# Edge stores placed before a dense pass, registers loaded at an earlier step boundary, and an inverse square root in ten operations, in a graph network kernel

### What is the reference?

```python
msg_base = relu(edge_attr @ W1.T + b1) @ W2.T + b2
for _ in range(4):
    msg = msg_base * h[j]                              # j = dst
    agg = segment_sum(msg, i, num_segments=N)          # i = src
    h = gru_cell(agg, h, W_ih, b_ih, W_hh, b_hh)
...
x = layernorm(x + h)        # (x - mean) / sqrt(var + 1e-5)
```

### Which lines change?

All 49 stores of x[target] are issued before the loop of the first dense pass, where 46 were and three were in its first three ticks. The 25 register loads that the waits of the scatter use are executed at the boundary between the first and the second step, ahead of that boundary's waits, where they were at the last boundary, behind its waits. The inverse square root starts from a scaled integer guess, takes one second-order step with fitted constants and one third-order step, ten operations where there were thirteen with three Newton steps; `newton_b` runs all of them in one tick (before: seven and six in two ticks), its scaling moves to one tick earlier, and the dense pass's schedule ends after 12 instead of 13 ticks.

```diff
--- before.py
+++ after.py
@@ -47,8 +47,7 @@
 B_REST = (N - (B_TILES - 1) * 512) // 4
 LO = A_TILES * 8
 
-NEWTON = 3
-NEWTON_OPS = 4 + 3 * NEWTON
+NEWTON_OPS = 10
 GALL = GROUPS * STEPS
 PAIRS = (GROUPS + 1) // 2
 
@@ -58,7 +57,7 @@
 NOL = 4
 ROW_AT = 12
 ROW_STEP = 43
-XI_BEFORE = 46
+XI_BEFORE = GROUPS
 PAUSE = 8
 NORM_AT = 402
 
@@ -129,14 +128,13 @@
         src_node = sb("src_node", [P, TILES], I32)
         src_row = sb("src_row", [P, TILES], I32)
         var = sb("var", [P, 32])
-        vhalf = sb("vhalf", [P, 16])
         rstd = sb("rstd", [P, 16])
         nt1 = sb("nt1", [P, 16])
         nt2 = sb("nt2", [P, 16])
-        newton_b_tiles = (vhalf, rstd, nt1, nt2)
+        newton_b_tiles = (rstd, nt1, nt2)
         var_s = sb("var_s", [P, 16])
-        newton_s_tiles = tuple(sb(f"newton_s{i}", [P, 16]) for i in range(4))
-        rstd_s = newton_s_tiles[1]
+        newton_s_tiles = tuple(sb(f"newton_s{i}", [P, 16]) for i in range(3))
+        rstd_s = newton_s_tiles[0]
         need = sb("need", [P, GROUPS], I32)
 
 
@@ -349,7 +347,7 @@
 
             return TICK[tick] if 0 <= tick < len(TICK) else None
 
-        DENSE_TICKS = ND + 13
+        DENSE_TICKS = ND + 12
         TICKS = max(len(TICK) + 4, DENSE_TICKS, NORM_AT + 3 * PAIRS + 1)
 
         def center_at(tick):
@@ -552,7 +550,7 @@
                 if 4 <= tick < NB + 4:
                     store_dense(tick - 4)
 
-                q, due = divmod(tick - 13 - NB, 4)
+                q, due = divmod(tick - 12 - NB, 4)
                 if 0 <= q < B_TILES // 4 and due == 0:
                     if q >= 1:
                         for m in range(4 * (q - 1), 4 * q):
@@ -624,6 +622,10 @@
                 pool.wait_ge(S[f"xm_stored{b}"], 16 * (A_TILES // 2))
             for G in range(GALL):
                 t, g = G // GROUPS, G % GROUPS
+                if g == 0 and t == 1:
+                    pool.wait_ge(S["need_set"], 1)
+                    stored_by = [pool.value_load(need[P - 1:P, pair_groups(p)[-1]:pair_groups(p)[-1] + 1], min_val=1, max_val=B_TILES)
+                                 for p in range(PAIRS)]
                 if g == 0 and t >= 1:
                     for b in range(2):
                         pool.wait_ge(S[f"hc_stored{b}"], 16 * len(range(b, t * GROUPS, 2)))
@@ -637,9 +639,6 @@
                     if t == 3:
                         for b in range(NYB):
                             pool.wait_ge(d_stored[b], 16 * len(range(b, NB, NYB)))
-                        pool.wait_ge(S["need_set"], 1)
-                        stored_by = [pool.value_load(need[P - 1:P, pair_groups(p)[-1]:pair_groups(p)[-1] + 1], min_val=1, max_val=B_TILES)
-                                     for p in range(PAIRS)]
                 if G >= 3:
                     pool.wait_ge(S["msg_ready"], G - 2)
                 for u in range(GT):
@@ -1418,24 +1417,29 @@
 
             def newton(n, step_sem, done, full, stats, v, tiles, w):
 
-                hf, r, a, b = (q[:, 0:w] for q in tiles)
+
+                r, a, b = (q[:, 0:w] for q in tiles)
                 if n == 0:
                     dve.wait_ge(full, stats)
                     ins = TS(v, v, 1.0 / HID, EPS, ALU.mult, ALU.add)
                 else:
                     dve.wait_ge(step_sem, done + n)
                 if n == 1:
-                    ins = TS(hf, v, -0.5, None, ALU.mult)
+                    ins = TS(r.bitcast(I32), v.bitcast(I32), -0.5, float(0x5F1FFFF9), ALU.mult, ALU.add)
                 elif n == 2:
-                    ins = TS(a.bitcast(I32), v.bitcast(I32), 1, None, ALU.logical_shift_right)
-                elif n == 3:
-                    ins = TS(r.bitcast(I32), a.bitcast(I32), -1.0, float(0x5F3759DF), ALU.mult, ALU.add)
-                elif n > 3 and n % 3 == 1:
+                    ins = STT(out=a, in0=r, scalar=-0.703952253, in1=r, op0=ALU.mult, op1=ALU.mult)
+                elif n == 5:
                     ins = TT(a, r, r, ALU.mult)
-                elif n > 3 and n % 3 == 2:
-                    ins = TT(b, a, hf, ALU.mult)
-                elif n > 3:
-                    ins = STT(out=r, in0=b, scalar=1.5, in1=r, op0=ALU.add, op1=ALU.mult)
+                elif n == 3 or n == 6:
+                    ins = TT(b, a, v, ALU.mult)
+                elif n == 4:
+                    ins = STT(out=r, in0=b, scalar=0.703952253 * 2.38924456, in1=r, op0=ALU.add, op1=ALU.mult)
+                elif n == 7:
+                    ins = TS(a, b, 0.375, -1.25, ALU.mult, ALU.add)
+                elif n == 8:
+                    ins = TT(b, a, b, ALU.mult)
+                elif n == 9:
+                    ins = STT(out=r, in0=b, scalar=1.875, in1=r, op0=ALU.add, op1=ALU.mult)
                 ins.then_inc(step_sem, 1)
 
             def var_b(c):
@@ -1443,8 +1447,8 @@
                 nc.vector.tensor_reduce(var[:, c // 4 % 2 * 16 + c % 4 * 4:c // 4 % 2 * 16 + c % 4 * 4 + 4],
                                         v3(sq_b[(NB + c) % 2], 4), AX_X, ALU.add).then_inc(S["b_var"], 1)
 
-            def newton_b(q, ops):
-                for n in ops:
+            def newton_b(q):
+                for n in range(NEWTON_OPS):
                     newton(n, S["b_newton"], q * NEWTON_OPS, S["b_var"], 4 * q + 4, var[:, q % 2 * 16:q % 2 * 16 + 16], newton_b_tiles, 16)
 
             def scale_b(c):
@@ -1460,12 +1464,10 @@
                 if c >= 9 and (c - 9) // 4 < B_TILES // 4:
                     q, i = (c - 9) // 4, (c - 9) % 4
                     if i == 0:
-                        newton_b(q, range(0, 7))
-                    elif i == 1:
-                        newton_b(q, range(7, NEWTON_OPS))
-                    else:
-                        scale_b(4 * q + 2 * (i - 2))
-                        scale_b(4 * q + 2 * (i - 2) + 1)
+                        newton_b(q)
+                    elif i < 3:
+                        scale_b(4 * q + 2 * (i - 1))
+                        scale_b(4 * q + 2 * (i - 1) + 1)
 
 
             def y_of(g):
@@ -1528,7 +1530,7 @@
                     s_add(last2)
                 if last is not None:
                     s_rhn(last)
-                if NB <= tick < ND + 13:
+                if NB <= tick < ND + 12:
                     norm_b(tick - NB)
                 if tick >= NORM_AT:
                     norm_s(tick)
```

### What does the profiler show before the change?

How to read it: one execution, slowest core, us unless ns; L and a number is a source line. 1 busy time by engine, 2 the same in 40 slices (tenths; PEclk the granted TensorE clock), 3 DMA queues, 4 the chain that set the end, 5 groups by cost and what they waited for, 6 DMA issues and landing times. The chain is left out here.

```text
span 3942.9 us, 59584 instructions
## 1 busy us (share of the span) xinstructions
PE 3183.9 (81%) x15098; PEld 2238.9 (57%) x15249; DVE 3301.2 (84%) x8321; ACT 2251.9 (57%) x5147; POOL 2829.8 (72%) x2757
## 2 busy tenths in 40 slices
PE   5679749999978888888888888889799998766663
PEld 3432224444457666666666666667677776554552
DVE  7899927777779888888888888888799999989983
ACT  2210038888856666666666666666666666444442
POOL 7777737777667777577777577776576666777775
PEclk8779979999989999999999999999999999878786
DMA  7963597888856666556556555556455444333331
GB/s 99 126 83 48 71 146 230 243 242 236 236 134 150 145 143 140 139 143 149 146 145 145 133 146 146 145 145 153 117 132 130 130 131 132 99 111 112 109 103 55
DMA packets 714044, 548.80 MB, mean 139 GB/s; under 512 B 434422, under 2 KB 590673, under 8 KB 713711
## 3 DMA queue, kind: packets, MB, share of 16 engines
q1 hardware_dynamic: 625903, 444.35, 45.3%
q0 software_dynamic: 87808, 100.64, 13.1%
HBM read 328.56 MB, written 218.81 MB: 139 GB/s over the span
## 5 line engine op out<-in xcount | busy, mean ns | idle before, releaser
L594 POOL DMA_INDIRECT early<-table,src_row x1176 | 1226.5, 1043 | 514.6 <-issue 421.1
L804 PE MATMUL psum<-gate_w,early 128*128 128x256 f32 x3136 | 753.6, 384 | 0.0
L821 PE MATMUL psum<-dense,gate_pair 128*128 128x256 f32 x1960 | 544.6, 402 | 169.4 <-ACT dense L966 169.4
L804 PEld LDWEIGHTS psum<-gate_w,early 128*128 128x128 f32 x3136 | 575.7, 194 | 64.5
L594 POOL DMA_INDIRECT early<-xm,src_node x392 | 418.1, 1067 | 151.0 <-issue 118.9
L821 PEld LDWEIGHTS psum<-dense,gate_pair 128*128 128x128 f32 x1960 | 365.3, 195 | 278.0 <-ACT dense L966 235.5
L1357 DVE TENSOR_TENSOR_SCAN early<-early,psum 64x512 f32<-64x512 f32 x392 | 496.3, 1266 | 29.1 <-PE psum L790 26.8
L660 POOL DMA_INDIRECT out_dram<-msgb,rep_idx x392 | 413.3, 1054 | 147.9 <-issue 128.1
L594 POOL DMA_INDIRECT early<-edge_rows,edge_idx x392 | 379.0, 967 | 173.6 <-issue 159.2
L828 PE MATMUL psum<-dense,gate_pair 128*128 128x256 f32 x980 | 338.2, 429 | 202.6 <-DVE dense L1401 199.0
L594 POOL DMA_INDIRECT msgb<-x_dram,early x392 | 388.3, 991 | 119.4 <-issue 119.1
(11 more groups left out here) (193 smaller groups left out, 6859.6 us busy)
## 6 DMA issues: line engine op xcount, KB each, us to landing
dense<-table SPq DMA_DIRECT2D x487, 128.0 KB
early<-run_mask SPq DMA_DIRECT2D x196, 256.0 KB
table<-early SPq DMA_DIRECT2D x147, 256.0 KB, 2.2
early<-table SPq DMA_DIRECT2D x147, 256.0 KB, 4.5
table<-dense SPq DMA_DIRECT2D x146, 256.0 KB, 3.6
table<-dense SPq DMA_DIRECT2D x292, 128.0 KB
xm<-dense SPq DMA_DIRECT2D x98, 260.0 KB, 4.6
early<-slot_x SPq DMA_DIRECT2D x98, 256.0 KB, 3.8
```

The lines of the kernel that those rows point to most:

```text
L594: pool.indirect_dma_start(out=o, out_offset=None, in_=rows, in_offset=bass.IndirectOffsetOnAxis(ap=idx, axis=0)).then_inc(s, 16)
L804: mm = nc.tensor.matmul(slot_gates[k % 2][:, u, :], X[k % 2][:, u * P:(u + 1) * P], gate_w[:, :], start=False, stop=(u == 3), skip_group_c ...
L821: mm = nc.tensor.matmul(bank[5][:, g * BW:(g + 1) * BW], gate_pair[:, g * P:(g + 1) * P], hTb[m % 3], start=True, stop=True)
```

### How long did it take before?

| what | before |
|---|---|
| time, median of 3 (lowest to highest) | 3936.54 us (3934.62 to 3939.66) |
| profiled execution: its own time | 3944.74 us |
| profiled execution: span in the trace | 3942.9 us |
| VectorE (DVE) busy | 3301.2 us (84%) |
| TensorE (PE) busy | 3183.9 us (81%) |
| GpSimd (POOL) busy | 2829.8 us (72%) |
| ScalarE (ACT) busy | 2251.9 us (57%) |

### What was predicted before the run?

The prediction took GpSimd to set the end: start of the scatters plus their length plus waits. Gains of 8.0 + 1 + 19.7 - 1, about 28 us, gave 3908 us, range 3891 to 3922.

### What happened to the run time?

The kernel needs nearly the same time, 0.45% less.

| | before | after |
|---|---|---|
| median of 10 runs each (lowest to highest) | 3940.15 us (3934.62 to 3951.11) | 3920.89 us (3914.91 to 3932.03) |
| profiled execution, its own time / span | 3944.74 / 3942.9 us | 3919.52 / 3917.8 us |
| VectorE busy | 3301.2 us | 3264.9 us |

The kernel is faster: ratio 0.9955, 95% interval [0.9943, 0.9967], some 18 us. Single traces differ by chance in stages that the change does not touch: from the first gather of step two to that of step three it takes 549 to 558 us in the eight traces of this document (555.2 before, 553.2 after).

A forecast was written before the change was run, and what follows sets the result against it.

The forecast's parts named there:

- the forecast of 28 us: Whole kernel: gain of about 28 us, summed as 8.0 + 1 + 19.7 - 1, to 3908 us.
- the end as the start of the scatters, plus their length, plus their waits: From about 3376 us GpSimd runs 392 scatters at about 1.3 us back to back, with waits of 19.7 us.
- gain 8.0 us at the last: Ahead of step four: VectorE's 8.0 us stand for the first gather goes once the register loads are hidden.
- the case that they were exposed: First boundary: the loads' 24 us show on GpSimd and the crowded tick eats Newton's saving, 3952 us; slower had chance 0.03.
- almost nothing of the ten operations while slots run: Dense pass beside slots: TensorE holds the chain in ticks without them; about 1 us comes from the first two slot norms.
- The term of 19.7 us: Scatters at the end: both waits for dense stores, 19.7 us, vanish, as stores come about 39 us earlier, scatters 9 us.
- the 27 us that the prediction gave it: Dense pass after the slots, where VectorE leads: some 43 uses of the shorter inverse square root save about 27 us.
- 1 us lost: Stores of x[target]: they only change places in a full queue, costing 1 us.

### Why the prediction had the right path to the end and too large a gain

**The main cause.** The change made the kernel some 18 us faster (ratio 0.9955 [0.9943, 0.9967]), by two parts. With the register loads moved alone the kernel took 0.9977 of the time before, 9 us less: an 8.0 us stall of VectorE for the first gather of the fourth step went. With the ten operations alone it took 0.9957, 17 us less: the dense pass stores earlier, and GpSimd's scatters, which had waited 19.7 us for its stores in the kernel before, no longer wait for them. The gain stayed below the forecast of 28 us mainly because the scatters themselves became longer, 420.9 us instead of 413.3.

**The end is GpSimd's.** The prediction took the end as the start of the scatters, plus their length, plus their waits. That is how the two traces add up: 13.45 us earlier start and 19.2 us less idle, less 7.6 us of longer scatters, make 25 us, the difference of the spans. It was tested as well: with the multiplication of the slots by their inverse square root left out, some 29 us less work on VectorE, the kernel gained only some 7.5 us on the whole change (0.9936 [0.9923, 0.9950] of the time before). An end set by the dense pass would have given 25 to 29.

**The loads.** The prediction let them hide at the first boundary, where GpSimd waits for stores anyway, and gain 8.0 us at the last. With them moved alone the pause ahead of step two was 24.55 us (23.74 before) and the one ahead of step four 33.46 us (48.43 before). In the traces of before and after the changed kernel's lead in VectorE's dense tiles grows across the last boundary from 0.8 to 10.7 us, so the 8.0 us were rather 10. One reading was wrong: the prediction took the pause of 48.43 us as 24 us, as at the other boundaries, plus 24 us of loads, its price for the case that they were exposed. Without the loads the pause is still 32 to 33 us, so they take some 15 us. The forecast's sum did not use that price.

**Ten operations in one tick.** A tick is the share of every engine in one tile of the dense pass and one half group of slots. The prediction expected almost nothing of the ten operations while slots run, since the ticks without them are held by TensorE. Over 84 ticks of the fourth step the changed kernel took 512.0 us against 514.7. The chain of waits of the changed kernel, from VectorE's addition of the candidate's bias in one tick to its scan two ticks on (start us, us, what):

```profile
3109.64 0.41 DVE dense L1400
...
3111.85 0.22 PE psum L812 x2
3112.07 0.43 PE psum L797 x2
3112.50 0.44 PE psum L789 x4
3112.94 1.73 PE psum L803 x8
3114.67 1.02 PE psum L820 x4
...
3117.59 0.38 PE psum L797
3117.97 0.45 PE psum L789 x4
3118.42 0.02 issue
3118.44 0.04 DVE early L1356
```

For over 8 us (3110.09 to 3118.42) TensorE is on the chain and VectorE is not, so less work of VectorE in these two ticks shortens little. From scan to scan (means over 20 rounds of four ticks) the four ticks took 6.82, 6.01, 6.10 and 5.46 us before, 24.4 in all, and 7.44, 5.47, 6.12 and 5.26 after, 24.3 in all: what the second tick gave, the first, with ten operations, took. Spread over two ticks, five and five, the same operations made them 6.41, 5.75, 6.11 and 5.46 us, 23.7 in all, and the kernel 11 us faster: ratio 0.9926 instead of 0.9955, with 11.6 us less from the first gather of step four to the first scatter.

**What failed: the wait was counted as pure gain, with scatters of unchanged length.** Of the forecast 28 us, 19.7 were to come from the waits for dense stores, and the whole came to some 18. The term of 19.7 us is the one that was mis-sized. The waits did go, but the 392 scatters took 420.9 us instead of 413.3, so 11.6 us are left of the term in the traces (19.2 less 7.6), and the forecast with 11.6 in place of 19.7 would have been 20 us. The traces alone show 25 us because the first scatter starts 13.45 us earlier in them, where 8 were forecast; these two executions lie 4.6 us above and 1.4 us below their medians, so that surplus is mostly chance. The longer scatters are no accident of one trace: three kernels with the ten operations in one tick have mean scatters of 1070, 1073 and 1074 ns, three with thirteen have 1051, 1054 and 1054. With the ten operations spread over two ticks it was 1066, so crowding them into one tick accounts for a part at most. The added length sits in a few scatters: six take over 2 us where three did, and 12 of the 21 that take over 1.3 us end some 0.86 us after the residual addition of a slot group, the last of up to five VectorE operations in a row with two inputs in SBUF, the on-chip memory. Rows of five are as many in both kernels: 11 stand among the scatters before and after. But before, 4 of them held a scatter to their end, and after, 8; it is 4 in each of the three kernels with thirteen operations, 8 or 9 in the three with ten in one tick, and 7 with ten in two ticks. When the slots' scaling, two of that row, was left out, no scatter took over 2 us and the mean fell to 1046 ns; the time was lower too, though within the overlap of the intervals. So the scatters are held behind that row of operations, and as the scatters set the end, the hold lengthens it. Why more of the rows meet a scatter with the ten operations was not tried and stays open.

The Trainium skill, page "SBUF — State Buffer", section "Who interferes with whom", states that a VectorE instruction with two SBUF inputs contends with a GpSimd instruction that reads SBUF, while a tensor_reduce on this chip never does. Taken as such an instruction, since it reads its row indices from SBUF, the scatter agrees in the trace: the one of 3.40 us ended 0.86 us after the last two-input addition, and a reduction of 0.69 us ran in between.

**The dense pass.** Of the 27 us that the prediction gave it for the operations behind the slots, 19.5 came (the changed kernel's lead in the start of the same tile grows from 12.85 to 32.3 us). Part of the saved work turned into waits for ScalarE: from 3430 to 3840 us VectorE stood 15.1 us for it ahead of the dense tiles' first difference (4.7 before) and 17.4 us ahead of the slots' variance (12.8 before). This cost nothing, as the stores came early enough all the same.

**The stores of x[target].** The prediction counted 1 us lost. With these stores moved alone the ratio was 1.0008 [0.9997, 1.0018]; without them the other two parts took 0.9940 [0.9925, 0.9955], with them 0.9955 [0.9943, 0.9967]. Both point to a loss of 3 to 6 us, neither proves one, and the early stall of the dense pass that they could lengthen differs by 5 us among four kernels with 46 stores ahead, and by 17 us among four with 49, two of which ran on another chip. What of the 10 us between forecast and result is theirs stays open.

### What carries over to other kernels?

Where an engine waits for a slower partner, the wait is an upper bound of what a faster partner gives: the work that no longer waits runs beside other work, and its own length has to be forecast too. In a pipeline whose ticks two engines hold in turn, ask in which ticks the saved operations stand: taken from ticks that the other engine holds they give little, and packed into one tick they cost there; spread over the ticks that their engine holds, the same ten operations gave 11 us more. Register loads belong in a pause that another wait already fills.

### What did the runs show of the hardware?

Back-to-back VectorE operations with two inputs in SBUF hold GpSimd's indirect DMA instructions: 3.40 us for one that takes 0.98 us undisturbed, ended 0.86 us after the last of them. The 25 register loads took about 15 us of GpSimd's time (48.43 less 33.46), some 0.6 us each, an estimate. 26 stores of 256-byte rows kept SyncE's queue 76.6 us in the changed kernel, some 3 us each, and the dense pass stood 52.15 us behind them; in the traces of three other kernels the same 26 took 66.1, 66.4 and 80.7 us. SyncE's timeline of the changed kernel:

```profile
467.01 76.63 SPq L413 DMA_DIRECT2D edge_rows<-msgb  x26
543.77 3.39 SPq L437 DMA_DIRECT2D dense<-x_dram  x2
547.21 0.42 SPq L458 DMA_DIRECT2D xm<-dense  x1
```
